# Four x tiles loaded at once, x and weights in alternation, LoRA's A kept in SBUF, and a second chunk multiplied 128 columns at a time, in a transformer layer on eight cores

## The chip, the cores and the metric

The kernel runs on the 8 cores of one Trainium2 chip. All cores run the same program, each on its own half of one of four sequences, with no communication. The metric is the device time of the slowest core in microseconds (us). A run is the median of several executions; one more execution was profiled.

## What is computed

One pre-norm transformer layer in float32, on x of shape (4, 2048, 4096). The kernel multiplies in bfloat16.

```python
x = x + attn(layernorm(x), wq, wk, wv, wo)
x = x + ffn(layernorm(x), gate, kernel, bias, lora_A, lora_B, lora_A_shared, lora_B_shared)
...
scores = jnp.einsum('bghqd,bhdk->bhqk', q, k) / jnp.sqrt(128.0)
scores = jax.nn.softmax(scores, axis=-1)
values = jnp.einsum('bhqk,bhkd->bhqd', scores, v)
...
out = x @ kernel + bias + (x @ A_eff.T) @ B_eff.T + (x @ A_shared.T) @ B_shared.T
```

There are 8 K and V heads of 128 and 4 Q heads for each. The scores sum over these four (index g), so the kernel adds the four Q weight slices of a head first and forms one Q per head.

A_eff and B_eff are one of 16 LoRA pairs of rank 32, picked by a one-hot gate per sequence; they are formed as gate-weighted sums.

## The kernel before, in words

**Tiles.** A core owns 1024 tokens (x_own) and needs K and V also of the other 1024 (x_oth). x comes in 16 tiles of 128 tokens by 4096, 2 MB each: t = 0 to 7 of x_oth, t = 8 to 15 of x_own. Each goes through layer norm 1 and a transposition, and lands in a chunk xc of 512 tokens: tiles 0 to 3 in chunk 0, 4 to 7 in chunk 1, 8 to 11 in chunk 2, 12 to 15 in chunk 3, which uses the same SBUF as chunk 0.

**One tile's way.** SP loads it into xb[t % 2] (L238), two buffers; from t = 2 on it waits until ScalarE has normalised tile t - 2 (`a_norm`, L237). VectorE computes statistics in `bn1` (8 instructions at L486, then L470 and L472), ScalarE takes the root (L300), VectorE the reciprocal and the product (`ln_scale`, L477, L479), ScalarE writes the normalised rows into the one buffer xtm (L304, `sqrt_norm`). TensorE transposes them, 32 blocks in four groups of 8 into psS (`ln_t`, L639), VectorE copies groups 0 and 1 to the chunk (`evac_lt1`, L495), ScalarE groups 2 and 3 (L314). ScalarE may overwrite xtm only when TensorE has transposed the tile before. VectorE's program reads, for t = 1 to 12,

```python
for t in range(1, 13):
    bn1(t)
    evac_lt1(t - 1)
    ln_scale(t)
```

so the copies of a tile stand behind the statistics of the next one.

**Groups.** K and V of x_oth are formed from 16 weight slices of 128 columns, K and V of head 0, K and V of head 1, and so on. The slices are read as float32 and cast to bfloat16 by DMAs on POOL's queue (`load_slice`, L862), into four ring buffers (a fifth comes later, on the memory of xtm). A group is one slice times one chunk of 512 tokens: 32 matmuls of 512 columns into one PSUM bank, psP0 or psP1 in turn (`proj_oth`, L645), copied out by ScalarE (`evac_oth`, L320 for K, L325 for V). V is transposed back four blocks at a time (`vt_oth`, L667) and copied again (L331). The order of the 32 groups is `oth_group`: groups 0 to 3 are slices 0 to 3 on chunk 0, groups 4 to 7 the same slices on chunk 1, then slices 4 to 13 with both chunks in turn, then slices 14 and 15 on chunk 0 (28, 29) and on chunk 1 (30, 31). A ring buffer is reloaded when the last group of its slice is done. `T_AFTER` says after which group which tile is transposed: tiles 4 to 7 after groups 0 to 3, tiles 8 to 11 after groups 9, 11, 13, 15; tiles 12 to 15 stand around the halves of groups 30 and 31.

**Own tokens.** Groups 32 on are K, V and Q of the own tokens, 6 per head, in quarters of 8 matmuls (`proj_own`), three quarters per step g of 64. `FIRST_HEAD` and `OTHER_HEADS` give the order of the six. Q's weights are four slices that POOL's DMAs add up in place (`add_wq`, L878 the first, L880 the accumulating ones, each in two halves, each waiting for the one before). In the first head POOL issues K, then Q's parts 0 and 1, then V (which waits for group 30), then Q's parts 2 and 3, then K of head 1. Between the quarters stand scores, transposes of P and P times V of the attention, from step g = 5 on.

**LoRA.** In steps 8 to 39 VectorE forms the gate-weighted sums of 32 pieces of 512 KB that SP loads into lraw (`lora`, L538 and L541), first A, then B, rounds each into lout, and SP stores them to DRAM (s_tmpa, s_tmpb). Before the last phase SP reads A back into A_cat in pieces of 32 elements (L281) and B into B_cat (L283); POOL reads the shared parts (L928, L929), A's also in pieces of 32 elements. A_cat lies on memory that is busy until then.

**The last phase** (kernel times the second layer norm's result, kerb slices on POOL's queue, `ker_quarter`, L814) begins with the first four token tiles; then come 64 matmuls with A_cat (L837) for both chunks, their copy Ax_bf (L462), and the products with B_cat (`lora_mm`, L820).

**Queues.** Every engine takes its instructions strictly in the order written, and a wait holds what stands behind it. SP issues x, LoRA pieces, x again, outputs; POOL issues all weights; ScalarE issues the loads of the residual in the last phase.

## Time and profile before

| | |
|---|---|
| runs shown | 1476.84, 1477.36, 1478.05 us |
| median | 1477.36 us |
| the profiled execution's own time | 1481.19 us |
| its span (core 6, the slowest) | 1479.6 us |
| spans of the eight cores | 1466.4 to 1479.6 us |
| mean granted TensorE clock of the cores | 0.973 to 0.984 |
| TensorE matmul busy | 1382.7 us (93%) |
| VectorE, ScalarE, POOL busy | 606.0, 369.5, 93.3 us |
| DMA | 231.54 MB, mean 156 GB/s |

A row of a timeline reads: start in us from the span's start, duration, engine, line of the kernel, operation, output <- inputs, how many instructions of the kind follow each other; in brackets the idle time of the engine before it and what ended it. PE is TensorE, ACT is ScalarE, DVE is VectorE. In a DMA row the last number is the time from issue to landing. The chain is the sequence of work that ended last. Matmuls are pipelined: the drain of the last one of a row (about 0.16 us) overlaps the next row.

### The profile page before, as it was taken

To read this page: it belongs to the slowest core of one execution; us is meant where nothing else is said; L and a number is where in the kernel's file an instruction comes from. 1 tells how busy PE (TensorE), PEld (TensorE's weight loads), DVE (VectorE), ACT (ScalarE), POOL (GpSimd) and SP (SyncE) were. 2 spreads that over 40 slices of the span, in tenths; PEclk is the share of its full clock that TensorE was granted. 3 is DMA by queue.
4 is the path that set the end of the run, shared out by engine and by line. 5 is a ranking of instruction groups with operands and counts; after the bars stand their busy time and mean duration, and the time that the engine had idled before them with its cause. 6 is when DMAs were issued, how large, how long until landed. Compare 5 with 4: busy or idle time off the path is not lost.

```text
span 1479.6 us, 20625 instructions; the slowest of 8 cores (1466.4 to 1479.6 us)
## 1 busy us (share of the span) xinstructions
PE 1382.7 (93%) x7936; PEld 701.2 (47%) x7936; DVE 606.0 (41%) x866; ACT 369.5 (25%) x385; POOL 93.3 (6%) x142
## 2 busy tenths in 40 slices
PE   1198999988999999999999999997999999999999
PEld 1144554444455555555555555553444444444443
DVE  3553241020566767765555696730311111111111
ACT  3352341142333333333333346450000000000000
POOL 0000000011110111101110000010000000000000
PEclk9599999998999999999999999998999999999999
DMA  8867674479998998979974547799977376485410
GB/s 212 213 201 182 145 193 113 80 146 152 143 177 157 180 165 160 179 135 144 144 118 70 143 171 232 295 193 219 191 193 159 106 177 135 122 186 117 117 57 36
DMA packets 56366, 231.54 MB, mean 156 GB/s; under 512 B 13840, under 2 KB 13840, under 8 KB 42768
## 3 DMA queue, kind: packets, MB, share of 16 engines
q0 software_dynamic: 23744, 109.59, 47.5%
q1 hardware_dynamic: 23312, 103.86, 20.4%
q10 hardware_dynamic: 9216, 16.78, 4.1%
q8 instruction: 67, 1.10, 0.3%
q14 instruction: 27, 0.22, 0.1%
HBM read 305.70 MB, written 34.08 MB: 230 GB/s over the span
## 4 chain that ended last, share of the span: by engine, by line
PE 84%; DMA 8%; DVE 4%; ACT 2%; issue 1%; DVEq 0%; SPq 0%; ACTq 0%; POOLq 0%
PE psP L645 35%; PE psS L814 15%; PE psP L814 7%; PE psP L787 5%; PE psT L730 4%; PE psS L717 4%; DMA xb<-x_oth 3%; PE psO L742 3%; PE psO L814 3%; PE psT L814 3%; DMA A_cat<-last 3%; DVE stats L486 2%; PE psS L639 2%; ACT xtm L304 2%; PE psS L837 1%
## 5 line engine op out<-in xcount | busy, mean ns | idle before, releaser
L645 PE MATMUL psP<-xc,ring 128*128 128x512 bf16 x2560 | 588.9, 381 | 17.8 <-DVE xc L495 17.8
L645 PEld LDWEIGHTS psP<-xc,ring 128*128 128x128 bf16 x2560 | 245.6, 98 | 290.1 <-issue 23.2
L814 PE MATMUL psS<-kerb,xn2c 128*128 128x512 bf16 x1024 | 226.6, 379 | 0.0
L516 DVE TENSOR_REDUCE asm<-psS 128x1 f32<-128x2048 f32 x64 | 146.5, 2289 | 102.8 <-PE psS L717 102.7
L386 ACT ACTIVATE P<-psS,asm 128x2048 bf16<-128x2048 f32 x64 | 125.9, 1967 | 170.3 <-DVE asm L516 148.9
L814 PEld LDWEIGHTS psS<-kerb,xn2c 128*128 128x128 bf16 x1024 | 97.6, 98 | 120.8 <-issue 7.5
L522 DVE COPY PT<-psT 128x1024 bf16<-128x1024 bf16 x128 | 88.3, 690 | 87.6 <-PE psT L730 87.5
L787 PE MATMUL psP<-wos,O_fm 128*128 128x512 bf16 x512 | 114.4, 379 | 0.3 <-DVE xr L566 0.3
L814 PE MATMUL psP<-kerb,xn2c 128*128 128x512 bf16 x512 | 113.6, 379 | 0.0
L486 DVE BATCH_NORM_STATS2 stats<-xb 128x6 f32<-128x512 f32 x128 | 77.5, 679 | 67.8 <-DMA xb<-x_oth 48.7
L622 DVE TENSOR_TENSOR res<-res,psS 128x512 f32<-128x512 f32 x32 | 22.0, 688 | 182.6 <-PE psS L820 182.6
L639 PE MATMUL psS<-idn,xtm 128*128 128x128 bf16 x512 | 40.8, 252 | 58.7 <-ACT xtm L304 58.3
L730 PEld LDWEIGHTS psT<-idn,P 128*128 128x128 bf16 x1024 | 67.2, 98 | 32.4 <-issue 5.8
L730 PE MATMUL psT<-idn,P 128*128 128x128 bf16 x1024 | 78.0, 219 | 3.1 <-DVE PT L522 3.1
L814 PEld LDWEIGHTS psP<-kerb,xn2c 128*128 128x128 bf16 x512 | 48.9, 98 | 59.8 <-issue 3.2
L787 PEld LDWEIGHTS psP<-wos,O_fm 128*128 128x128 bf16 x512 | 49.3, 98 | 56.7 <-issue 1.2
L614 DVE TENSOR_TENSOR res<-res,bias_sb 128x512 f32<-128x512 f32 x64 | 43.7, 684 | 64.7 <-DMA bias_sb<-bias_b 59.6
L639 PEld LDWEIGHTS psS<-idn,xtm 128*128 128x128 bf16 x512 | 38.2, 116 | 62.3 <-issue 61.1
L304 ACT ACTIVATE xtm<-xb,stats 128x4096 bf16<-128x4096 f32 x16 | 60.8, 3800 | 18.3 <-DVE stats L479 12.9
L880 POOL DMA_DIRECT2D ring<-wq x48 | 42.7, 896 | 253.8 <-DMA ring<-wq 248.6
L814 PE MATMUL psO<-kerb,xn2c 128*128 128x512 bf16 x256 | 57.1, 379 | 0.0
L814 PE MATMUL psT<-kerb,xn2c 128*128 128x512 bf16 x256 | 57.1, 379 | 0.0
(80 smaller groups left out, 872.6 us busy)
## 6 DMA issues: line engine op xcount, KB each, us to landing
ring<-wq POOLq DMA_DIRECT2D x64, 512.0 KB, 9.1
kerb<-ker POOLq DMA_DIRECT2D x32, 1024.0 KB, 20.1
xb<-x_oth SPq DMA_DIRECT2D x8, 2048.0 KB, 11.7
ring<-wk POOLq DMA_DIRECT2D x16, 1024.0 KB, 11.2
ring<-wv POOLq DMA_DIRECT2D x16, 1024.0 KB, 12.4
xb<-x_own SPq DMA_DIRECT2D x8, 2048.0 KB, 9.3
xr<-x_own SPq DMA_DIRECT2D x8, 2048.0 KB, 10.1
s_xnew<-xr SPq DMA_DIRECT2D x8, 2048.0 KB, 9.5
```

What stands on the lines that cost most here:

```text
L304: e.activation(dst, src, AF.Identity, scale=st(t, 4), bias=st(t, 5)).then_inc(a_norm, 1)
L386: e.activation(P[n % 2][:, :], psS[:, :], AF.Exp, bias=nmx[n % 2], accum_out=sexp[n % 2]).then_inc(a_exp, 1)
L486: op = e.bn_stats(st(t, 16 + 6 * k, 6), xb[t % 2][:, k * 512:(k + 1) * 512])
L516: e.tensor_reduce(nmx[n % 2], psS[:, :], AX.X, ALU.max, negate=True).then_inc(v_max, 1)
L522: e.tensor_copy(PT3[:, half * 8:(half + 1) * 8, (m % 2) * 128:(m % 2 + 1) * 128], psT3).then_inc(v_pt, 1)
L639: op = e.transpose(psL[:, g * 1024 + k * 128:g * 1024 + (k + 1) * 128], src[:, kc * 128:(kc + 1) * 128], idn[:, :])
L645: op = e.matmul(psP[gid % 2], w[:, kc * 128:(kc + 1) * 128], x[:, kc * CH:(kc + 1) * CH], start=(kc == 0), stop=(kc == NKC - 1))
L717: op = e.matmul(psS[:, c * 512:(c + 1) * 512], q, kk[:, (c % 2) * CH:(c % 2 + 1) * CH], start=True, stop=True)
L730: op = e.transpose(psTb[:, k * 128:(k + 1) * 128], P[m % 2][:, blk * 128:(blk + 1) * 128], idn[:, :])
L742: op = e.matmul(psO[:, 0:256], v[:, (blk % 8) * 128:(blk % 8 + 1) * 128], PT3[:, blk, :], start=(blk == 0), stop=(blk == 15))
L787: op = e.matmul(psP[w % 2], O_fm[:, hh * TOWN + qt * 128:hh * TOWN + (qt + 1) * 128], wos[cb][:, hh * 512:(hh + 1) * 512], start=(hh == 0) ...
L814: op = e.matmul(cbank[t], xt[:, kc * CH + (t % 4) * 128:kc * CH + (t % 4 + 1) * 128], kerb[j % 9][:, k * 512:(k + 1) * 512], start=(kc == ...
```

## The change

x gets four buffers for tiles 0 to 7 (two of them on the memory of chunk 2) and two afterwards. SP issues x0 to x3 at once; x4 waits for slice 1 to land, x5 for slice 2, x6 for x4, x7 for x5, x8 for x7. POOL's slices 0 to 2 wait for x3, slice 3 for x4. Normalised rows get a second buffer xtm1 for tiles up to 11. VectorE copies tiles 3 to 7 ahead of the next statistics. Groups 4 to 7 (slices 0 to 3 on chunk 1) are formed tile by tile: after the transposes of each of tiles 4 to 7 come 4 x 32 matmuls of 128 columns into four banks (psP0, psP1, psT, psO), and all four groups count as done with tile 7. Tiles 12 to 14 are transposed after groups 29, 30, 31, tile 15 in step g = 1 of the own tokens, and the first head's order becomes K0, V0, Q0, K1, V1, Q1. The scores of a head also wait for K1. A_cat gets memory of its own: VectorE rounds the sum of A straight into it, and the shared A, loaded as one more LoRA piece, is copied there at step 40. The store of A to DRAM and the two reads of A in the last phase go.

```diff
@@ -23,7 +23,7 @@
-FIRST_HEAD = [("K", 0), ("V", 0), ("K", 1), ("Q", 0), ("V", 1), ("Q", 1)]
+FIRST_HEAD = [("K", 0), ("V", 0), ("Q", 0), ("K", 1), ("V", 1), ("Q", 1)]
 OTHER_HEADS = [("K", 0), ("K", 1), ("Q", 0), ("V", 0), ("V", 1), ("Q", 1)]
@@ -50,7 +50,7 @@
 V_OTH = [gi for gi, (sl, c) in enumerate(OTH) if sl % 2]
-T_AFTER = {0: 4, 1: 5, 2: 6, 3: 7, 9: 8, 11: 9, 13: 10, 15: 11}
+T_AFTER = {9: (8,), 11: (9,), 13: (10,), 15: (11,), 29: (12,), 30: (13,), 31: (14,)}
...
@@ -118,9 +117,10 @@
     lout = sb("lout", [128, 1024], BF16, 62)
-    xb = [sb("xb0", [128, D], F32, 96), sb("xb1", [128, D], F32, 112)]
-    xtm = sb("xtm", [128, D], BF16, 128)
+    A_cat = sb("A_cat", [128, 2 * 1024], BF16, 203.5)
+
+    xb = [sb(f"xb{i}", [128, D], F32, off) for i, off in enumerate((96, 112, 64, 80))]
+    xtm = [sb("xtm0", [128, D], BF16, 128), sb("xtm1", [128, D], BF16, 192)]
...
@@ -153,12 +152,28 @@
     psOb = psO.bitcast(BF16)
+    qbank = [psP[0], psP[1], psT, psO]
     cbank = [psP[0], psP[1], psT, psO] + [psS[:, i * 512:(i + 1) * 512] for i in range(4)]
+    def x_buf(t):
+        return t % 4 if t < 8 else t % 2
+
+    def x_loads(t):
+        return t // 4 + 1 if t < 8 else (t - 8) // 2 + 3
+    def xtm_buf(t):
+        return xtm[t % 2 if t < 12 else 0]
+    def xtm_before(t):
+        return t - 2 if t <= 12 else t - 1
...
@@ -231,22 +245,27 @@
             for t in range(16):
                 src = x_oth if t < 8 else x_own
-                if t >= 2:
-                    e.wait_ge(a_norm, t - 1)
-                e.dma_start(out=xb[t % 2][:, :], in_=src[(t % 8) * 128:(t % 8 + 1) * 128, :]).then_inc(d_x[t % 2], 16)
+                if t >= 4:
+                    e.wait_ge(a_norm, t - 3 if t < 10 else t - 1)
+                if t in (4, 5):
+                    e.wait_ge(d_ring[t - 3], 16)
+                if t in (6, 7):
+                    e.wait_ge(d_x[t - 6], 32)
+                if t == 8:
+                    e.wait_ge(d_x[3], 32)
+                e.dma_start(out=xb[x_buf(t)][:, :], in_=src[(t % 8) * 128:(t % 8 + 1) * 128, :]).then_inc(d_x[x_buf(t)], 16)
             e.wait_ge(t_grp, 32)
-            for k in range(32):
+            for k in range(33):
                 if k >= 2:
                     e.wait_ge(v_lora, k - 1)
-                e.dma_start(out=lraw[k % 2][:, :], in_=(lat if k < 16 else lbt)[k % 16]).then_inc(d_lraw[k % 2], 16)
-                if k == 17:
-                    e.wait_ge(v_lout, 1)
-                    e.dma_start(out=s_tmpa, in_=lout[:, :]).then_inc(d_tmp[0], 16)
+                src = lat[k] if k < 16 else lbt[k - 16] if k < 32 else last
+                e.dma_start(out=lraw[k % 2][:, :], in_=src).then_inc(d_lraw[k % 2], 16)
             e.wait_ge(v_lout, 2)
-            e.dma_start(out=s_tmpb.rearrange("r (a c) -> (r a) c", a=4), in_=lout[:, :]).then_inc(d_tmp[1], 16)
+            e.dma_start(out=s_tmpb.rearrange("r (a c) -> (r a) c", a=4), in_=lout[:, :]).then_inc(d_tmp, 16)
@@ -277,9 +296,7 @@
             e.wait_ge(d_xnew[6], 16)
-            e.wait_ge(d_tmp[0], 16)
-            e.dma_start(out=A3[:, :, 0:32], in_=s_tmpa.rearrange("p (kc r) -> p kc r", r=32)).then_inc(d_acat[0], 16)
-            e.wait_ge(d_tmp[1], 16)
+            e.wait_ge(d_tmp, 16)
             e.dma_start(out=B_cat[0:32, :], in_=s_tmpb).then_inc(d_bcat[0], 16)
@@ -299,12 +316,12 @@
                 e.wait_ge(v_ln[t % 2], 5 * (t // 2) + 5)
-                if t >= 1:
-                    e.wait_ge(t_lt, 4 * t)
+                if 2 <= t < 16:
+                    e.wait_ge(t_lt, 4 * xtm_before(t) + 4)
                 e.activation(dst, src, AF.Identity, scale=st(t, 4), bias=st(t, 5)).then_inc(a_norm, 1)
-                sqrt_norm(t, xb[t % 2][:, :], xtm[:, :])
+                sqrt_norm(t, xb[x_buf(t)][:, :], xtm_buf(t)[:, :])
@@ -315,14 +332,15 @@
                 sl, c = OTH[gi]
+                src = qbank[sl] if 4 <= gi < 8 else psP[gi % 2]
                 e.wait_ge(t_grp, gi + 1)
                 if sl % 2 == 0:
-                    e.activation(Koth[sl // 2][:, c * CH:(c + 1) * CH], psP[gi % 2], AF.Copy).then_inc(a_grp, 1)
+                    e.activation(Koth[sl // 2][:, c * CH:(c + 1) * CH], src, AF.Copy).then_inc(a_grp, 1)
                         e.wait_ge(t_vt, k - 1)
-                    e.activation(vf[k % 2][:, :], psP[gi % 2], AF.Copy).then_inc(a_grp, 1)
+                    e.activation(vf[k % 2][:, :], src, AF.Copy).then_inc(a_grp, 1)
@@ -333,29 +351,39 @@
-            evac_lt1(0)
-            norm1(2)
-            evac_lt1(1)
-            norm1(3)
+            for t in (0, 1):
+                evac_lt1(t)
+                norm1(t + 2)
             evac_lt1(2)
             evac_lt1(3)
+            evac_oth(0)
+            evac_oth(1)
             norm1(4)
-            for gi in range(31):
+            evac_oth(2)
+            evac_vt_oth(1)
+            evac_oth(3)
+            evac_lt1(4)
+            evac_vt_oth(3)
+            for t in (5, 6, 7):
+                norm1(t)
+                evac_lt1(t)
+            norm1(8)
+            for gi in range(4, 32):
                 evac_oth(gi)
-                if gi >= 1 and gi - 1 in V_OTH:
+                if gi in (8, 9):
+                    evac_vt_oth(2 * gi - 11)
+                elif gi >= 11 and gi - 1 in V_OTH:
                     evac_vt_oth(gi - 1)
-                if gi in T_AFTER:
-                    evac_lt1(T_AFTER[gi])
-                    norm1(T_AFTER[gi] + 1)
-                if gi == 29:
-                    norm1(13)
-                    evac_lt1(12)
-                    norm1(14)
-                    evac_lt1(13)
-            norm1(15)
-            evac_lt1(14)
-            evac_lt1(15)
-            evac_oth(31)
+                if gi == 7:
+                    norm1(9)
+                elif gi in (9, 11, 13):
+                    evac_lt1(T_AFTER[gi][0])
+                    norm1(T_AFTER[gi][0] + 2)
+                elif gi == 15:
+                    evac_lt1(11)
+                elif gi in (29, 30, 31):
+                    norm1(gi - 16)
+                    evac_lt1(gi - 17)
@@ -393,6 +421,8 @@
+                if g == 1:
+                    evac_lt1(15)
             def bn1(t):
-                e.wait_ge(d_x[t % 2], 16 * (t // 2 + 1))
+                e.wait_ge(d_x[x_buf(t)], 16 * x_loads(t))
...
@@ -496,19 +526,20 @@
             ln_scale(0)
-            for t in range(1, 13):
-                bn1(t)
-                evac_lt1(t - 1)
+            for t in range(1, 16):
+                if 4 <= t <= 8:
+                    evac_lt1(t - 1)
+                if 10 <= t <= 13:
+                    evac_lt1(t - 2)
+                if t != 14:
+                    bn1(t)
+                if t == 13:
+                    bn1(14)
                 ln_scale(t)
-            bn1(13)
-            bn1(14)
-            ln_scale(13)
-            evac_lt1(12)
-            ln_scale(14)
-            evac_lt1(13)
-            bn1(15)
-            evac_lt1(14)
-            ln_scale(15)
+                if t <= 3:
+                    evac_lt1(t - 1)
+                if t >= 13:
+                    evac_lt1(t - 1)
             evac_lt1(15)
@@ -542,9 +573,10 @@
                     e.wait_ge(v_lora, k + 1)
-                    if k == 31:
-                        e.wait_ge(d_tmp[0], 16)
-                    e.tensor_copy(lout[:, :], lacc[:, :]).then_inc(v_lout, 1)
+                    if k == 15:
+                        e.tensor_copy(A3[:, :, 0:32], lacc.rearrange("p (kc r) -> p kc r", r=32)).then_inc(v_lout, 1)
+                    else:
+                        e.tensor_copy(lout[:, :], lacc[:, :]).then_inc(v_lout, 1)
@@ -558,6 +590,9 @@
                     lora(g - 8)
+                if g == 40:
+                    e.wait_ge(d_lraw[0], 16 * 17)
+                    e.tensor_copy(A3[:, :, 32:64], lraw[0].rearrange("p (kc r) -> p kc r", r=32)).then_inc(v_lout, 1)
@@ -669,22 +704,34 @@
             for t in range(4):
-                ln_t(t, xtm)
-            for gi in range(30):
+                ln_t(t, xtm_buf(t))
+            for gi in range(4):
                 proj_oth(gi, range(32))
-                if gi >= 1 and gi - 1 in V_OTH:
+            vt_oth(1)
+            for t in range(4, 8):
+                ln_t(t, xtm_buf(t))
+                if t == 4:
+                    vt_oth(3)
+                    e.wait_ge(a_grp, 4)
+                    e.wait_ge(a_vt, 2)
+                e.wait_ge(v_lt, 2 * t + 2)
+                e.wait_ge(a_lt, 2 * t + 2)
+                cols = slice((t - 4) * 128, (t - 3) * 128)
+                for sl in range(4):
+                    for kc in range(NKC):
+                        x0 = kc * CH + cols.start
+                        op = e.matmul(qbank[sl][:, cols], ring[sl][:, kc * 128:(kc + 1) * 128],
+                                      xc[1][:, x0:x0 + 128], start=(kc == 0), stop=(kc == NKC - 1))
+                    if t == 7:
+                        op.then_inc(t_grp, 1)
+            for gi in range(8, 32):
+                proj_oth(gi, range(32))
+                if gi in (8, 9):
+                    vt_oth(2 * gi - 11)
+                elif gi >= 11 and gi - 1 in V_OTH:
                     vt_oth(gi - 1)
-                if gi in T_AFTER:
-                    ln_t(T_AFTER[gi], xtm)
-            ln_t(12, xtm)
-            proj_oth(30, range(16))
-            ln_t(13, xtm)
-            proj_oth(30, range(16, 32))
-            vt_oth(29)
-            ln_t(14, xtm)
-            proj_oth(31, range(16))
-            ln_t(15, xtm)
-            proj_oth(31, range(16, 32))
+                for t in T_AFTER.get(gi, ()):
+                    ln_t(t, xtm_buf(t))
@@ -705,7 +752,7 @@
                 h, i = divmod(n, 8)
-                e.wait_ge(a_grp, own_group(h, "Q", i // 4) + 1)
+                e.wait_ge(a_grp, max(own_group(h, "Q", i // 4), own_group(h, "K", 1)) + 1)
                 if n == 0:
@@ -760,6 +807,8 @@
                     vt_oth(31)
+                if g == 1:
+                    ln_t(15, xtm_buf(15))
                 if n >= 3 and n % 2 == 1:
@@ -829,8 +878,7 @@
                     ln_t(23, x2tm)
-            e.wait_ge(d_acat[0], 16)
-            e.wait_ge(d_acat[1], 16)
+            e.wait_ge(v_lout, 3)
             e.wait_ge(a_lt, 64)
@@ -881,9 +929,9 @@
                 if n == 0:
-                    e.wait_ge(d_x[1], 16)
-                if n == 1:
-                    e.wait_ge(d_x[1], 32)
+                    e.wait_ge(d_x[3], 16)
+                if n == 3:
+                    e.wait_ge(d_x[0], 32)
                 load_slice(n, (wv if n % 2 else wk)[n // 2])
-                    e.dma_start(out=A3[:, :, 32:64], in_=last.rearrange("p (kc r) -> p kc r", r=32)).then_inc(d_acat[1], 16)
                     e.dma_start(out=B_cat[32:64, :], in_=lbst).then_inc(d_bcat[1], 16)
```

## Rows read from the trace of the kernel before

**Rows 1.** the page, busy tenths in 40 slices of 37 us

```profile
PE   1198999988999999999999999997999999999999
```

**Rows 2.** waits, 0 to 130 us: total us, times, longest

```profile
PE psS L639 <- ACT xtm L304: 49.0, 5, 24.7
```

**Rows 3.** timeline, 0 to 190 us: start, us, engine, line, what, idle before

```profile
12.91 4.84 DVE L486 BATCH_NORM_STATS2 stats<-xb 128x6 f32<-128x512 f32 x8 [12.91 <-DMA xb<-x_oth]
...
19.47 0.67 POOL L862 DMA_DIRECT2D ring<-wk  x1 [18.77 <-DMA xb<-x_oth]
...
20.57 4.83 DVE L486 BATCH_NORM_STATS2 stats<-xb 128x6 f32<-128x512 f32 x8
...
20.75 3.80 ACT L304 ACTIVATE xtm<-xb,stats 128x4096 bf16<-128x4096 f32 x1 [0.68 <-DVE stats L479]
...
26.23 0.20 ACT L300 ACTIVATE stats<-stats 128x1 f32<-128x1 f32 x1 [1.68 <-DVE stats L472]
...
75.09 8.79 PE L645 MATMUL psP<-xc,ring 128*128 128x512 bf16 x32 [14.90 <-DVE xc L495]
...
83.72 1.95 PE L639 MATMUL psS<-idn,xtm 128*128 128x128 bf16 x32
...
85.32 1.94 ACT L314 ACTIVATE xc<-psS 128x1024 bf16<-128x1024 bf16 x2 [0.74 <-PE psS L639]
...
85.39 1.29 DVE L495 COPY xc<-psS 128x1024 bf16<-128x1024 bf16 x2
...
142.14 13.98 PE L645 MATMUL psP<-xc,ring 128*128 128x512 bf16 x64
```

**Rows 4.** chain that ended last, 0 to 420 us: start, us, what

```profile
48.72 19.14 DMA xb<-x_oth
...
163.25 1.79 PE psS L639 x32
```

**Rows 5.** DMA issues of single slices, windows at 43, 44.5 and 128 us

```profile
ring<-wv POOLq DMA_DIRECT2D x1, 1024.0 KB, 10.7
...
ring<-wk POOLq DMA_DIRECT2D x1, 1024.0 KB, 23.6
ring<-wv POOLq DMA_DIRECT2D x1, 1024.0 KB, 34.9
...
ring<-wk POOLq DMA_DIRECT2D x1, 1024.0 KB, 10.1
```

**Rows 6.** windows of 1 us: engines, then granted clock, DMA share, GB/s

```profile
113.00:114.00 1.00, 1.00 (x11) 1.00 (x11) 1.00 (x3) 0.13 (x1) 0.00 (x0) 0.50 0.00 0
```

**Rows 7.** timeline of core 7, TensorE alone

```profile
111.37 1.95 PE L639 MATMUL psS<-idn,xtm 128*128 128x128 bf16 x32 [1.66 <-ACT xtm L304]
```

**Rows 8.** timeline, 310 to 352 us, and 975 to 1019 us

```profile
310.60 1.95 PE L639 MATMUL psS<-idn,xtm 128*128 128x128 bf16 x32
...
323.02 0.55 POOL L862 DMA_DIRECT2D ring<-wv  x1 [14.92 <-PE psP L645]
...
337.11 3.57 PE L639 MATMUL psS<-idn,xtm 128*128 128x128 bf16 x32 [8.16 <-ACT xtm L304]
...
346.36 26.06 PE L645 MATMUL psP<-xc,ring 128*128 128x512 bf16 x120
...
351.11 0.53 POOL L878 DMA_DIRECT2D ring<-wq  x1 [3.87 <-DMA ring<-wq]
...
975.23 0.51 POOL L929 DMA_DIRECT2D B_cat<-lbst  x1
...
1019.05 16.47 PE L837 MATMUL psS<-xn2c,A_cat 128*64 128x512 bf16 x64 [10.64 <-DMA A_cat<-last]
```

**Rows 9.** chain that ended last, 300 to 360 us and 980 to 1040 us

```profile
316.52 9.02 DMA xb<-x_own
...
973.53 45.20 DMA A_cat<-last
```

**Rows 10.** DMA issue of B_cat's second half, KB, us to landing

```profile
B_cat<-lbst POOLq DMA_DIRECT2D x1, 256.0 KB, 44.1
```

More of the change, by code:

```diff
@@ L103, in build_nc @@
     s_xnew = nc.dram_tensor("s_xnew", [TOWN, D], F32, kind="Internal").ap()
-    s_tmpa = nc.dram_tensor("s_tmpa", [128, 1024], BF16, kind="Internal").ap()
     s_tmpb = nc.dram_tensor("s_tmpb", [32, D], BF16, kind="Internal").ap()
@@ L143, in build_nc @@
     kerb = [sb(f"kerb{i}", [128, D], BF16, off) for i, off in enumerate((192, 168, 176, 184, 50, 136, 128, 144, 160))]
-    A_cat = sb("A_cat", [128, 2 * 1024], BF16, 96)
     B_cat = sb("B_cat", [64, D], BF16, 100)
@@ L183, in build_nc @@
         d_gate = sem("d_gate")
-        d_x = [sem("d_x0"), sem("d_x1")]
+        d_x = [sem(f"d_x{i}") for i in range(4)]
         d_ring = [sem(f"d_ring{i}") for i in range(5)]
@@ L187, in build_nc @@
         d_lraw = [sem("d_lraw0"), sem("d_lraw1")]
-        d_tmp = [sem("d_tmpa"), sem("d_tmpb")]
+        d_tmp = sem("d_tmp")
         d_wos = [sem(f"d_wos{i}") for i in range(8)]
@@ L192, in build_nc @@
         d_ker = [sem(f"d_ker{i}") for i in range(9)]
-        d_acat = [sem("d_acat0"), sem("d_acat1")]
         d_bcat = [sem("d_bcat0"), sem("d_bcat1")]
@@ L485, in bn1 @@
                 for k in range(8):
-                    op = e.bn_stats(st(t, 16 + 6 * k, 6), xb[t % 2][:, k * 512:(k + 1) * 512])
+                    op = e.bn_stats(st(t, 16 + 6 * k, 6), xb[x_buf(t)][:, k * 512:(k + 1) * 512])
                 op.then_inc(v_ln[t % 2], 1)
```

## The prediction

> Names used here: x0 to x15 are the x tiles in order of loading, s0, s1, ... the K and V weight slices, group n is the n-th product of a slice with one chunk of x.
>
> **What bounds it now.** I read the busy shares in 40 slices first: TensorE is at 9 or more nearly throughout, except the first two slices (75 us), one around 110 us, one around 335 us and one around 1010 us [rows 1]. The matmul rate elsewhere isn't touched by the change, so those three holes are all there is to win. Then the waits of the first 130 us: TensorE waits 49.0 us for ScalarE's normalised rows [rows 2]. The timeline shows why [rows 3]. x0 lands at 12.8 us and x1 at 18.7, but only two x buffers exist. Group 0 starts at 75.09, after 14.90 us of idleness, waiting for VectorE's copy of x3: VectorE takes its orders in turn, and the statistics of x4 stand ahead of that copy. x4 came at 67.9, 19.14 us after its issue [rows 4], because it shares the DMA engines with s1, s2, s3. The hole at 335 us is x15, loaded only when x13's normalisation frees its buffer [rows 8, 9]. The one at 1010 is a DMA of LoRA's A, 45.20 us long [rows 9].
>
> **Part 1, the start.** Loads: x0 to x3 are issued together. x1 landed 5.9 us behind x0 [rows 3], so I put x2 at 24.6 and x3 at 30.5. That assumes that the tiles land one after another. Layer norm: VectorE now sets the pace. One tile costs from the start of statistics to the normalisation 6.55 us (x1: 5.66 from 20.57 to the root at 26.23, then 0.9 for root, reciprocal and product, the copies standing between in the old order left out), and with the 1.3 us of copies of the tile before about 7.7 per tile. From 12.9, with one table load (the gap to 20.75), x3 is normalised at 46.4 and its transposes, at half clock 3.6 us, and copies are done at 51.3. The x loads hide in this: x3 is asked for at 36. Group 0 starts at 51.5, not 75.1. At half clock at first it takes 8.8, groups 1 and 2 6.9 each: TensorE reaches group 3 at 74.1.
>
> Slices: s0, s1, s2 now wait for x3 (30.7). One slice almost alone takes 10.7 (s1). s1, s2 and x4 together were in 24.3 us after 43.6, 8.1 each; s3 took 11.8 more beside x5, 5.9 each [rows 4, 5]. I take 7.2 a transfer: s0 at 41.4, s1 at 48.6 (then x4 is issued), s2 about 58, x4 about 62. s3 waits for x4 on POOL's queue and shares the engines with x5 and x6: 62 plus two transfers is 77. So group 3 starts 2.9 us late, at 77, and costs 6.9 plus 1.9, since after such a gap the clock starts at half: after 2.7 us of idleness at 110 the granted clock read 0.50, which is 1.2 GHz [rows 6], and on a core with a gap of 1.66 us the transposes kept 1.95 us, full speed [rows 7]. The transposes of x4 start at T4 = 86. With s3 on time it would be 81.3, with s3 at 82 it would be 89.
>
> Second chunk: the 4 groups are now done as 4 x tiles of 512 matmuls in all, 128 columns each. No 128-column product of this kind is in the trace. The nearest row is the transposes, each with its own weight load: 32 in 1.79 us, 0.056 us each [rows 4]; the far end is the 512-column pace, 0.216 (64 in 13.98 us with the drain of the last, at 142.14). I take 0.056: 7.16 us per tile, 28.6 in all against 27.6 before, 1 us of extra work. But each tile now waits for its own path. Statistics of tile t+1 stand on VectorE behind the copies of tile t, so the second buffer for normalised rows doesn't overlap them. From the start of one tile's transposes: copies done at 2.1 (85.39 plus 1.3 in the old trace), statistics to normalisation 6.55, normalisation 3.80, 0.2 to TensorE: 12.65 per tile. TensorE's own share is 1.8 transposes, products from 3.65 (ScalarE's two copies end at 87.26, for transposes begun at 83.72), 7.16 more: 10.8, less than 12.65. x5, x6 and x7 (about 70, 78, 85) are early. x7's transposes start at 86 + 38 = 124. The first slice's last quarter ends 3.65 + 1.8 later, 129.5. Only then may s4 overwrite s0; in the kernel before, s4 was issued at 128.6. It lands 10.1 us later [rows 5], at 139.8, and the gap costs 1.9 of clock: group 8 runs as if from 141.7. Before, it began at 149.05 (142.14 plus one group) [rows 3]. **Gain 7.4 us.** Most of the 23 us won at group 0 goes to this chain and to s4.
>
> What else is queued there: evacuations of groups 4 to 7 stand on ScalarE behind x8's normalisation (until about 136); s4's landing hides them, and without that cover they would hold group 8 until 138. SP's new waits (s1, s2, x4, x5, x7 landed) hold back only x loads that VectorE wants 10 us or more later. s5 to s7 are issued within 6 us of s4, sooner than the pace of 13.8 us per slice needs.
>
> **Part 2, x12 to x15.** Before, from x12's transposes (310.60) to group 32's first quarter done (346.36 less 0.2), TensorE had 22.9 us of work (4 transposes of 1.79, 72 products of 0.216, 0.2) in 35.5, the largest gap 8.16 us and the last transposes slow (3.57) [rows 8]. Now x12 to x14 have buffers in time and x15's transposes come one quarter into the own chunk; x15 (9.02 us to land [rows 9]) is asked for 6 us after x12's transposes start, is normalised at about +26 and transposed near +27.5 instead of +26.5: about 1 us is lost. But the first head's Q comes as third product, not fourth. Its accumulated load was complete at 351.11, 28 us after V's issue at 323.02 [rows 8]; V's issue follows group 30, +9.4 now, so Q is there at +37.5 and wanted at about +36.5. V itself lands some 9 us before it's wanted. The same point (group 34) would have come at +47.8 in the old order of products. **Gain 10.3 us**, of which a slow Q could take 5 back. Head 1's Q follows on the same queue; I cost it at nothing, since the rest of head 0's products and scores on TensorE covers it; without that cover it would hold head 1's third product.
>
> **Part 3, LoRA's A.** The wait of 10.64 us before L837 goes, and so do its slow first matmuls: 64 took 16.47 where 0.216 each gives 13.8, so 2.65 [rows 8]. **Gain 13.3 us** on this core. Next in line is B_cat's second half: issued at 975.2, it landed after 44.1 us, at 1019.3, behind A's small pieces [rows 8, 10]. It is wanted at about 1022.8 (1008.4, where the 10.64 us begin, plus 13.8 and 0.6 for the copy), so even with no relief it is hidden. The extra 512 KB load and one more copy of 1024 columns on VectorE (under 1.5 us, by the 1.29 for two copies) lie in the attention part, where TensorE is at 9 and more; the two gathers and the store of A go.
>
> **Sum.** 7.4 + 10.3 + 13.3 = 31.0 off the profiled execution's 1481.2 (span 1479.6), which is 1450. The median shown, 1477.4, is 3.8 lower; 1477.4 less 31 is 1446. Bounds: part 1 from 3 to 17, part 2 from 5 to 12, part 3 from 8 (cores other than the slowest waited less) to 13.3: 1435 to 1461.
>
> **Rivals.**
> (a) The clock stays at half in the second chunk's stage. Each tile has two gaps of about 1.8 us around 1.8 us of transposes; 1.66 kept the clock, 2.7 lost it. At half speed a tile costs 5.5 to its products and 14.3 for them, 19.8: x7's transposes at 145.4, s4 at 164.6, group 8 as from 166.5, a loss of 17.4. With parts 2 and 3: 1471. Chance 0.12. Against it: the 7.16 us of dense products in every turn.
> (b) The four x tiles share the engines evenly and all land at about 31. Then group 0 starts near 69.6, x4's transposes at 99.4, group 8 as from 155: a loss of 6, 1460. For it: s2 and x4, in flight together, landed within 0.3 us of each other. Against it: x0 and x1 were issued together and landed 5.9 us apart. Chance 0.10.
> (c) Slower than before: weight loads aren't hidden behind 128 columns. The profile gives a load 98 ns; if it stood bare before 56 ns of product, a matmul would take 0.154, a tile's products 19.7, x7's transposes would start at 156, group 8 as from 176.8: 27.7 lost against 23.6 won, 1481.5. It decides from 0.144 us per matmul on. At the far end of 0.216 it is 1507. The transposes' 0.056 speak against it. Chance 0.04.
> (d) Part 1 gives more, if s3 is on time and the clock holds: group 8 as from 135, 1439. Chance 0.14.
>
> To (c): the Trainium skill ("TensorE: Matmul & The Clock Gate", section "Back-to-back issue gap") says that a stream of weight loads and matmuls at 128 columns sustains about 81 ns each, as both set the spacing. By it a tile's products would take 10.4 us, TensorE would bind at 14.05 a tile, and the sum would be about 5 us smaller, 1451. The trace's pairs at 0.056 don't bear it out.
>
> **How the numbers follow.** Forecast 1446 with 0.58 for its own range, (a) 0.12, (b) 0.10, (c) 0.04, (d) 0.14, 0.02 for a stall that I don't see which cancels the gain. A measurement of this kernel can tell about 0.2% from no change (3 us). Slower is (c) and half of the rest (0.05), same the other half and 0.01 of (a) (0.02), faster what remains (0.93). The range 1433 to 1467 holds the forecast, (b), (d) and a milder (a), with the clock lost in one or two of the turns; it leaves out the full (a), (c) and the rest.
>
> **What would show it.** Right: group 0 near 51, group 3 waiting for s3 near 77, transposes of x4 to x7 some 12.7 us apart with TensorE at full clock, group 8 waiting for s4 near 140, no gap over 2 us from group 29 to group 34, and L837 directly behind L814. Wrong: 128-column products spaced well over 0.056, half clock between 86 and 135, x0 landing after 20, or a wait for Q or B_cat in the place of x15 or A.

## The result and the profile after

The changed kernel takes **1464.1 us** (median of 4 runs, 1463.6 to 1466.5) against 1477.4 (1476.8 to 1478.1): ratio 0.9913, 95% interval 0.9896 to 0.9930. It is faster by 13.3 us. The forecast was 31, so the size was wrong, and the measured time lies inside the range only near its slow end. In some executions the cores of one die ran at a lower granted clock and took longer: times below are medians of the others, and s3_free's trace is read on cores 0 to 5 only.

The profiled execution took 1463.6 us, its span is 1462.1. First the cores, span and mean granted clock of each:

```profile
core 0: 1450.9 us, clock 0.988
core 1: 1461.6 us, clock 0.988
...
core 4: 1462.1 us, clock 0.986
core 5: 1453.2 us, clock 0.987
...
```

One core of each pair (0 and 1, 2 and 3, ...) is 8 to 11 us behind the other here. Which one it is changes from one execution to the next. The time is that of a late one. Core 4 is read below unless another is named.

The busy tenths of TensorE, in 40 slices of 37 us, answer to [rows 1]:

```profile
PE   1776999998999999999999999999999999999999
```

The holes of before at 335 and at 1010 us are gone from this view. The start is reshaped rather than filled: 1, 7, 7, 6 where 1, 1, 9, 8 stood. The waits of TensorE to 150 us answer to [rows 2] (columns as there):

```profile
PE psS L674 <- ACT xtm L321: 39.3, 6, 24.5
PE psP L680 <- DMA ring<-wv: 6.9, 1, 6.9
PE psP L680 <- DMA ring<-wk: 5.7, 1, 5.7
```

Two waits are new: one for slice s3 (wv) and one for s4 (wk). TensorE's timeline shows their places and answers to [rows 3]:

```profile
51.05 23.09 PE L680 MATMUL psP<-xc,ring 128*128 128x512 bf16 x96 [1.33 <-ACT xc L331]
81.06 9.63 PE L680 MATMUL psP<-xc,ring 128*128 128x512 bf16 x32 [6.92 <-DMA ring<-wv]
...
90.75 1.95 PE L674 MATMUL psS<-idn,xtm 128*128 128x128 bf16 x32
...
95.16 5.36 PE L723 MATMUL psP<-xc,ring 128*128 128x128 bf16 x64 [2.24 <-ACT voth L349]
...
103.93 1.95 PE L674 MATMUL psS<-idn,xtm 128*128 128x128 bf16 x32
107.62 3.73 PE L723 MATMUL psP<-xc,ring 128*128 128x128 bf16 x64 [1.73 <-ACT xc L331]
...
129.09 1.95 PE L674 MATMUL psS<-idn,xtm 128*128 128x128 bf16 x32 [1.59 <-ACT xtm L321]
```

Group 0 starts at 51.05, 24 us earlier than before. Group 3 then waits 6.92 us for s3, the transposes of x4 come at 90.75, and each further tile takes 12.58 us. The chain that ended last (start, us, what) names what sets these times:

```profile
32.76 17.13 DMA ring<-wv
49.95 12.28 DMA xb<-x_oth
62.77 17.84 DMA ring<-wv
...
118.51 4.76 DVE stats L516 x8
125.03 3.81 ACT xtm L321
...
135.25 10.05 DMA ring<-wk
145.76 9.70 PE psP L680 x32
...
320.66 22.84 DMA ring<-wq
344.03 7.96 DMA ring<-wq
```

It runs through transfers (s1, x4, s3), then through VectorE's statistics and ScalarE's normalisation once per tile, then s4. Group 8 starts at 145.76 and takes 9.70 us where 6.91 is full speed: it runs as if from 148.55, and before it began at 149.05. So **of the 24 us won at group 0, half a microsecond is left at group 8 on this core**. On core 0, one of the early ones, s4 was issued 3 us sooner (132.06) and landed faster (7.6 us after its issue, not 10.1). The wait that ended last there was that for ScalarE's copies of groups 4 to 7, and group 8 ran as if from 141.75. Its timeline:

```profile
140.29 8.54 PE L680 MATMUL psP<-xc,ring 128*128 128x512 bf16 x31 [3.41 <-ACT vf L343]
148.66 0.39 PE L702 MATMUL psT<-idn,vf 128*128 128x128 bf16 x4
```

The clock, in windows (columns as in [rows 6]):

```profile
148.00:149.00 1.00, 1.00 (x4) 0.29 (x2) 0.00 (x0) 0.00 (x0) 0.00 (x0) 0.50 0.80 229
100.00:129.00 29.00, 22.45 (x393) 21.84 (x391) 13.88 (x28) 14.96 (x9) 0.00 (x0) 1.00 0.19 74
```

The granted clock is 1.00 (2.4 GHz) all through the chunk of 128-column products, gaps of 1.59 to 1.73 us included, and 0.50 (1.2 GHz) after the gap of 5.69. Around x12 to x15 and at LoRA's A the timeline answers to [rows 8]:

```profile
310.17 1.95 PE L674 MATMUL psS<-idn,xtm 128*128 128x128 bf16 x32
...
319.58 0.55 POOL L910 DMA_DIRECT2D ring<-wv  x1 [11.29 <-PE psP L680]
...
328.02 0.90 SPq L266 DMA_DIRECT2D lraw<-lat  x2
...
352.33 15.66 PE L680 MATMUL psP<-xc,ring 128*128 128x512 bf16 x64 [5.21 <-DMA ring<-wq]
...
369.04 0.59 PE L764 MATMUL psS<-koth,qown 128*128 128x512 bf16 x2 [1.05 <-ACT kown L395]
...
1003.95 14.00 PE L885 MATMUL psS<-xn2c,A_cat 128*64 128x512 bf16 x64
```

x15 is waited for 1 us at most, but Q comes late and TensorE idles 5.21 us for it. Before L885 (the old L837) there is no wait.

I cut every profile at three marks: the transposes of x12, the first score product (L764 here), the end. "Rest" is from the scores to the end. Means over the 8 cores (6 for s3_free), worked out from their timelines, with the largest core where it matters:

| kernel | x12 at | x12 to scores | rest | rest, largest |
|---|---|---|---|---|
| before | 308.8 | 62.7 | 1100.7 | 1106.1 |
| after | 306.5 | 57.3 | 1092.8 | 1093.4 |
| after, again | 308.1 | 58.0 | 1093.2 | 1095.0 |
| part 3 alone | 308.8 | 62.6 | 1093.0 | 1094.1 |
| parts 3 and 2 | 309.6 | 58.2 | 1092.8 | 1093.7 |
| part 1 alone | 309.3 | 61.8 | 1099.5 | 1105.4 |
| 512 columns | 324.5 | 58.2 | 1092.7 | 1093.5 |
| statistics first | 303.4 | 57.3 | 1093.1 | 1094.5 |
| s3 with s0 to s2 | 297.1 | 57.9 | 1092.9 | 1093.5 |
| Q fourth | 307.1 | 51.5 | 1092.8 | 1094.3 |
| LoRA pieces late | 307.4 | 54.3 | 1092.6 | 1092.9 |
| four together | 294.1 | 51.3 | 1092.6 | 1093.1 |
| s4 in a spare buffer too | 295.2 | 51.5 | 1094.1 | 1096.7 |

From the slowest core of before (core 6: 310.60, 62.9, 1106.1) to that of after (core 4: 310.17, 58.9, 1093.1) the three stages gave 0.4, 4.0 and 13.0 us: 17.5 in the profiled executions. Of these, 3.8 lie in the profiled execution of before being above its median.

### The profile page after: what moved, and what is told of

It is laid out like the page before. It is cut to its first block, busy times and chain, and to the rows that moved or that the text cites. A ratio compares the mean times of both kernels' runs of the same rounds, so it can differ in the third digit from the quotient of the medians.

```text
span 1462.1 us, 21386 instructions; the slowest of 8 cores (1450.9 to 1462.1 us)
## 1 busy us (share of the span) xinstructions
PE 1385.3 (95%) x8320; PEld 715.8 (49%) x8320; DVE 606.4 (41%) x867; ACT 369.6 (25%) x385; POOL 91.6 (6%) x141
## 4 chain that ended last, share of the span: by engine, by line
PE 86%; DMA 9%; DVE 2%; issue 1%; ACT 1%; SPq 0%; POOL 0%; DVEq 0%; ACTq 0%; POOLq 0%
PE psP L680 33%; PE psS L863 15%; PE psP L863 8%; PE psP L836 6%; PE psT L777 4%; PE psT L863 4%; PE psO L863 4%; PE psS L764 4%; PE psO L789 3%; DMA xb<-x_oth 3%; DMA ring<-wv 2%; DMA ring<-wq 2%; PE psS L674 2%; PE psS L885 1%; PE psS L869 1%
## 5 line engine op out<-in xcount | busy, mean ns | idle before, releaser
L680 PE MATMUL psP<-xc,ring 128*128 128x512 bf16 x2432 | 566.0, 383 | 19.1 <-DMA ring<-wv 6.9
L680 PEld LDWEIGHTS psP<-xc,ring 128*128 128x128 bf16 x2432 | 234.2, 99 | 282.0 <-issue 32.5
L516 DVE BATCH_NORM_STATS2 stats<-xb 128x6 f32<-128x512 f32 x128 | 77.4, 677 | 31.5 <-DMA xb<-x_oth 26.3
L777 PEld LDWEIGHTS psT<-idn,P 128*128 128x128 bf16 x1024 | 67.2, 98 | 32.4 <-issue 5.8
L674 PE MATMUL psS<-idn,xtm 128*128 128x128 bf16 x512 | 37.2, 240 | 40.5 <-ACT xtm L321 40.3
L525 DVE COPY xc<-psS 128x1024 bf16<-128x1024 bf16 x32 | 20.7, 685 | 89.8 <-PE psS L674 89.8
## 6 DMA issues: line engine op xcount, KB each, us to landing
ring<-wk POOLq DMA_DIRECT2D x16, 1024.0 KB, 10.3
```

What stands on the lines that cost most here:

```text
L516: op = e.bn_stats(st(t, 16 + 6 * k, 6), xb[x_buf(t)][:, k * 512:(k + 1) * 512])
L674: op = e.transpose(psL[:, g * 1024 + k * 128:g * 1024 + (k + 1) * 128], src[:, kc * 128:(kc + 1) * 128], idn[:, :])
L680: op = e.matmul(psP[gid % 2], w[:, kc * 128:(kc + 1) * 128], x[:, kc * CH:(kc + 1) * CH], start=(kc == 0), stop=(kc == NKC - 1))
L777: op = e.transpose(psTb[:, k * 128:(k + 1) * 128], P[m % 2][:, blk * 128:(blk + 1) * 128], idn[:, :])
```

## The experiments

Each "ratio" is to the kernel before on the same chip, with its 95% interval. The runs were made on several chips, on which the kernel before took 1476.3 to 1480.3 us, so kernels are compared by their ratios and by the marks above rather than by their times.

### The parts one by one

**a_only**: the kernel before with part 3 alone (A_cat at 203.5 KiB, A's copy by VectorE, no scratch, no gather).

```diff
-    A_cat = sb("A_cat", [128, 2 * 1024], BF16, 96)
+    A_cat = sb("A_cat", [128, 2 * 1024], BF16, 203.5)
...
+                    if k == 15:
+                        e.tensor_copy(A3[:, :, 0:32], lacc.rearrange("p (kc r) -> p kc r", r=32)).then_inc(v_lout, 1)
```

> The kernel before with LoRA's A in SBUF and nothing else of the change. My theory: the last phase gives what it was priced at, 10 to 13 us on the core that was slowest, so 1465 to 1468 us, nearly all that the whole change brought (1464.1). Rival: the gathers of A also slowed other work of the last phase or the cores share their DMA time, and it gives under 6 us (1472 or more), the rest of the gain having come from the start. The wait before the A matmuls (10.64 us) should be gone in either.

Measured: 1468.7, ratio 0.9929 (0.9889 to 0.9968): about 10 us by the ratio, 8 by the medians (1468.7 against 1476.8). The rest falls by 7.7 on the mean core and by 12.0 on the largest. Before, the wait for A differed from core to core (0 to 10.64 us), so a core that is late for another reason gains less.

**a_and_x12**, and once more as **a_and_x12_again**: part 3 and the new order of x12 to x15 with Q third, with the old start.

```diff
-FIRST_HEAD = [("K", 0), ("V", 0), ("K", 1), ("Q", 0), ("V", 1), ("Q", 1)]
+FIRST_HEAD = [("K", 0), ("V", 0), ("Q", 0), ("K", 1), ("V", 1), ("Q", 1)]
...
+                if gi >= 29:
+                    ln_t(gi - 17, xtm)
...
+                if g == 1:
+                    ln_t(15, xtm)
```

> The kernel before with A in SBUF and the new handling of tiles 12 to 15 with the new order of the first head, but the old start. My theory: this part gives 4 to 6 us (Q late by some 5), so 1460 to 1463 us, as fast as the whole change or faster: the new start adds nothing on the slowest core. Rival: the new start brings the 7 us that I forecast and this part little, then this is 1467 or more.

> As a_and_x12, measured again since its runs scattered too much to give a number. By its trace on the undisturbed cores the first scores come at 370 at the latest (369 in the changed kernel): 1461 to 1465 us, the same as the whole change within 0.2%. If the new start is worth 7 us, 1470.

The first measurement scattered too much to tell anything (0.9876, 0.9691 to 1.0061). The second: 1466.2, ratio 0.9912 (0.9898 to 0.9927). **after_again** ran beside it:

> The changed kernel itself on the same chip as the three others, as their yardstick: 1463 to 1466 us.

1468.1, ratio 0.9923 (0.9908 to 0.9937). Both times are above what was expected, but so is that of the kernel before on this chip (1480.3). So parts 3 and 2 alone give what the whole change gives: the new start adds nothing that the times can tell.

**start_only**: part 1 alone, on the kernel before.

```diff
-    xb = [sb("xb0", [128, D], F32, 96), sb("xb1", [128, D], F32, 112)]
-    xtm = sb("xtm", [128, D], BF16, 128)
+    xb = [sb(f"xb{i}", [128, D], F32, off) for i, off in enumerate((96, 112, 64, 80))]
+    xtm = [sb("xtm0", [128, D], BF16, 128), sb("xtm1", [128, D], BF16, 192)]
...
```

> The kernel before with the new start alone (four x tiles at once, alternation, second chunk by 128 columns), tiles 12 to 15, the first head and LoRA's A as before. My theory: the 23 us won at group 0 are spent on slice 3 (some 7 with the half clock), on the chain per tile and on s4's landing; group 8 runs as if from 148, so 1473 to 1478 us, within 0.3% of before. Rival: the start gives the 7 us of my forecast: 1468 to 1471.

1478.8 against 1480.3, ratio 0.9989 (0.9980 to 0.9999): a gain of 1.5 us (0.1 to 3.0 by the interval), where the forecast had 7.4. x12 comes at 309.3, 308.8 before. The wait for s3 is there again, up to 10.77 us on the slowest core:

```profile
83.05 9.05 PE L688 MATMUL psP<-xc,ring 128*128 128x512 bf16 x32 [10.77 <-DMA ring<-wv]
```

### What eats the start

**s3_free**: s3 is issued with s0 to s2 instead of behind x4.

```diff
-                if n == 3:
-                    e.wait_ge(d_x[0], 32)
```

> The changed kernel with slice 3 issued with slices 0 to 2, not behind x4. My theory: group 3 no longer waits (6.9 us and the half clock behind it go), the transposes of x4 start near 82 instead of 90.8, all that follows moves with them: 1455 to 1458 us. Rival: the slice takes its DMA time from x4 and the gain is lost at x4's transposes: 1462 or more.

1456.4, ratio 0.9841, with a wide interval (0.9708 to 0.9974), as one of the four executions took 1472.9. In its profile cores 0 to 5 ended at 1441.0 to 1452.8, where those of after had 1450.9 to 1462.1. TensorE's timeline on core 0:

```profile
50.59 27.57 PE L680 MATMUL psP<-xc,ring 128*128 128x512 bf16 x125 [1.79 <-ACT xc L331]
...
78.22 1.95 PE L674 MATMUL psS<-idn,xtm 128*128 128x128 bf16 x32
...
91.32 1.95 PE L674 MATMUL psS<-idn,xtm 128*128 128x128 bf16 x32
...
131.40 8.01 PE L680 MATMUL psP<-xc,ring 128*128 128x512 bf16 x31 [3.93 <-ACT vf L343]
```

Groups 0 to 3 run through without a gap, x4's transposes come at 78.2 instead of 87.6 on that core, and group 8 at 131.4 instead of 140.3. s3 does take time from x4, as the rival said: x4 landed at 65.5 instead of 60.0 on that core. But it was still in time (VectorE began its statistics at 65.7). On core 4, a late one, x4's transposes waited 0.2 us for it, so nothing is left to give there. The wait of s3 for x4 was thus loss alone, and it is passed on nearly in full: 9.4 us at x4's transposes, 8.9 at group 8, 9.4 at x12 on the mean of these six cores.

**stats_first**: on VectorE the statistics of x5, x6, x7 go ahead of the copies of the tile before them.

```diff
-                if 4 <= t <= 8:
+                if t in (4, 8):
                     evac_lt1(t - 1)
...
+                if 5 <= t <= 7:
+                    evac_lt1(t - 1)
                 ln_scale(t)
```

> The changed kernel with VectorE doing the statistics of tiles 5, 6, 7 ahead of the copies of the tile before. My theory: the 12.6 us from the transposes of one tile to the next are VectorE's and ScalarE's chain; without it TensorE sets the pace at 10.8, and group 8 comes 5 to 6 us earlier: 1458 to 1460 us. Rival: x tiles or TensorE's own work set the pace: no change (1463 to 1465).

1459.5, ratio 0.9889 (0.9866 to 0.9911). The timeline of core 1:

```profile
103.31 1.95 PE L676 MATMUL psS<-idn,xtm 128*128 128x128 bf16 x32
...
114.13 1.95 PE L676 MATMUL psS<-idn,xtm 128*128 128x128 bf16 x32
...
124.96 1.95 PE L676 MATMUL psS<-idn,xtm 128*128 128x128 bf16 x32
...
141.63 8.67 PE L682 MATMUL psP<-xc,ring 128*128 128x512 bf16 x27 [5.68 <-DMA ring<-wk]
```

The tiles come 10.8 us apart, not 12.6, and the gap before each tile's transposes is gone: TensorE's own share (10.8, as the prediction had it) binds now. Twice 1.8 us are won, not three times, since TensorE bound the first turn already; x12 comes 3.1 us earlier on the mean core. By the ratios, 3.5 us, the intervals of this and of after still overlap; the trace is the stronger evidence. That it was VectorE's order and not x's landing that set 12.6 is shown by this.

**cols_512**: groups 4 to 7 as 512 columns, once x7 is there.

```diff
-                src = qbank[sl] if 4 <= gi < 8 else psP[gi % 2]
+                src = psP[gi % 2]
...
-            for gi in range(8, 32):
+            for gi in range(4, 32):
                 proj_oth(gi, range(32))
```

> The changed kernel with groups 4 to 7 formed as before, 512 columns at a time after tile 7 is transposed. My theory: the pace in the stage is that of VectorE's and ScalarE's work per tile (12.6 us), TensorE would only wait for it and do 28 us of products afterwards: group 8 some 14 us later, 1474 to 1480 us. Rival: the 128-column products with their repeated weight loads and waits are what ate the gain; then this is no slower than the changed kernel, 1464 or less.

1481.9, ratio 1.0066 (1.0021 to 1.0110): slower than before. Of its eight executions six took 1480.3 to 1482.6 and two 1499; those of before on this chip took 1473.1 to 1478.1. TensorE's timeline on core 0:

```profile
105.02 3.57 PE L674 MATMUL psS<-idn,xtm 128*128 128x128 bf16 x32 [10.40 <-ACT xtm L321]
...
131.48 3.57 PE L674 MATMUL psS<-idn,xtm 128*128 128x128 bf16 x32 [9.66 <-ACT xtm L321]
```

The chain keeps its pace without the products, 13.2 us a tile at half clock, and the 28 us of products come behind it. x12 is 16 to 18 us later than in after. So the 128-column form is what lets the start break even at all: it fills the chain's idle time, and the chain is the limit.

### What holds Q

**q_fourth**: Q is the fourth product again, all else as in after.

```diff
-FIRST_HEAD = [("K", 0), ("V", 0), ("Q", 0), ("K", 1), ("V", 1), ("Q", 1)]
+FIRST_HEAD = [("K", 0), ("V", 0), ("K", 1), ("Q", 0), ("V", 1), ("Q", 1)]
```

> The changed kernel with the old order of the first head (K0, V0, K1, Q0, V1, Q1). My theory: the wait for Q's accumulated weights (5.2 us before group 34 on the slowest core) goes, as Q is wanted 6.9 us later and K1's tiles 12 to 15 are ready: 1458 to 1460 us, no wait over 1 us between groups 31 and 36. Rival: K1, now third, waits for tile 15 instead, and nothing is won (1463 to 1465).

1459.2, ratio 0.9884 (0.9865 to 0.9904); here too, and for the next run, the interval overlaps that of after, and the trace tells more. No wait for Q is left on any core, and x12 to the scores falls from 57.3 to 51.5 us. The slowest core's timeline, 318 to 365 us:

```profile
339.34 3.49 PE L674 MATMUL psS<-idn,xtm 128*128 128x128 bf16 x32 [2.18 <-ACT xtm L321]
342.88 20.67 PE L680 MATMUL psP<-xc,ring 128*128 128x512 bf16 x94
```

Only 2.18 us for x15 stay (up to 1.6 on the other cores), and the transposes behind them took 3.49 us, where 1.95 is full speed. So the new order of x12 to x15 by itself is worth 11.2 us of this stage (62.7 to 51.5), about what was forecast for part 2, and moving Q forward takes 5.8 of them back.

**lraw_late**: LoRA's first pieces wait for group 35 instead of 31.

```diff
-            e.wait_ge(t_grp, 32)
+            e.wait_ge(t_grp, 36)
```

> The changed kernel with the first LoRA pieces loaded four groups later. The third accumulation of Q's weights took up to 22.8 us after its issue instead of 18 in the kernel before, with the LoRA pieces (issued at 328 instead of 344.7) and x15 beside it. If the LoRA pieces are to blame, Q is complete 2 to 4 us earlier: 1460 to 1462 us. If x15 and V are, nothing moves: 1463 to 1465 and the wait stays above 4 us.

1460.1, ratio 0.9893 (0.9870 to 0.9915). Q stays third, and the wait is 1.6 to 3.0 us where after has 2.7 to 5.5:

```profile
350.47 13.97 PE L680 MATMUL psP<-xc,ring 128*128 128x512 bf16 x64 [2.69 <-DMA ring<-wq]
```

The stage falls by 3.0 us, half of what q_fourth gives; the clock holds on this core too (64 products in 13.97, in after 15.66). In after the two 512 KB pieces were issued at 328.02, in the middle of Q's accumulating loads. In the kernel before they came near the end of them:

```profile
344.65 1.18 SPq L244 DMA_DIRECT2D lraw<-lat  x2
```

From V's issue to Q complete it took 28.1 us before, 30.6 in after, 28.9 here (means of eight cores). So the pieces made up 1.7 of the 2.5 us by which Q's load got slower. The rest may be x15: in after it was in flight for 6.1 us past V's issue, before for 1.9. That was not tested.

### Together

**combo**: the four edits above (s3_free, stats_first, q_fourth, lraw_late) in one kernel.

> The changed kernel with slice 3 free, statistics first, the old order of the first head and late LoRA pieces together. If the stalls are independent they add up: 8 (slice 3) + 5 (statistics) + 5 (Q) = 18 us, 1445 to 1449 us. If the earlier stage only runs into s4's landing or into the DMA load of head 1, half of it: 1452 to 1456.

1443.9 (1442.9 to 1446.1), ratio 0.9784 (0.9764 to 0.9803), 32 us less than before by the ratio and better than both kernels. x12 comes at 294.1, 12 to 14 us earlier than in after. The stalls add up: s3_free won 9.4 us to x12 and stats_first 3.1, together 12.5, and here it is 12.4. From x12 to the scores it is 51.3, as with Q fourth alone (51.5), so late LoRA pieces give nothing more once Q has slack. On the slowest core:

```profile
51.07 29.80 PE L682 MATMUL psP<-xc,ring 128*128 128x512 bf16 x128 [1.33 <-ACT xc L331]
...
133.61 8.77 PE L682 MATMUL psP<-xc,ring 128*128 128x512 bf16 x32 [6.89 <-DMA ring<-wk]
```

What is left of the start's stall is s4's wait for its ring buffer, 6.89 us.

**s4_spare**: combo, with s4 in a buffer of its own that is loaded once x7 has landed, with ScalarE's evacuations of groups 4 to 7 ahead of x8's normalisation, and with the wait for the transposed V moved behind the second slice of x4's columns.

```diff
-    return n % 4 if n < 16 else (n - 16) % 5
+    return 5 if n == 4 else n % 4 if n < 16 else (n - 16) % 5
...
-            norm1(8)
             for gi in range(4, 32):
...
+                if gi == 7:
+                    norm1(8)
...
-                    e.wait_ge(a_vt, 2)
...
+                    if sl == 2 and t == 4:
+                        e.wait_ge(a_vt, 2)
```

> The combination (1443.9 us) with slice 4 in a buffer of its own on memory that is free until group 16, loaded once x7 is in, with ScalarE's evacuations of groups 4 to 7 ahead of x8's normalisation, and with the wait for the transposed V put before the third slice of tile 4. My theory: of the stage only s4's landing is left in front of group 8 (3.6 to 6.9 us idle, then half clock, 2.6 us more); with it gone 6 to 9 us are won: 1435 to 1438 us. Rival: the earlier load delays x8 or slice 5, or ScalarE's queue holds group 8 all the same: 1441 or more.

A miss: 1444.5 against 1480.3, ratio 0.9764 (0.9750 to 0.9778), which overlaps combo's interval; 6 to 9 us were expected, and 3 came by the ratios, none by the marks in the table. The timeline of the slowest core, 125 to 175 us:

```profile
142.64 13.98 PE L683 MATMUL psP<-xc,ring 128*128 128x512 bf16 x64
162.81 0.58 PE L705 MATMUL psT<-idn,vf 128*128 128x128 bf16 x4 [6.19 <-ACT vf L343]
```

and its ScalarE:

```profile
157.33 0.20 ACT L317 ACTIVATE stats<-stats 128x1 f32<-128x1 f32 x1 [12.94 <-DVE stats L503]
158.27 3.80 ACT L321 ACTIVATE xtm<-xb,stats 128x4096 bf16<-128x4096 f32 x1 [0.74 <-DVE stats L510]
161.98 1.06 ACT L343 ACTIVATE vf<-psP 128x512 bf16<-128x512 f32 x2
```

and VectorE's:

```profile
151.66 4.84 DVE L517 BATCH_NORM_STATS2 stats<-xb 128x6 f32<-128x512 f32 x8 [8.80 <-DMA xb<-x_own]
```

The wait before group 8 is gone, as meant. But ScalarE now sits 12.94 us waiting for the statistics of the next x tile (x10) with V's evacuation queued behind, and TensorE loses 6.19 us a little later. x12 is at 295.2, no earlier than in combo. The stall was moved to an engine's queue, not removed. x10 landed late for the new pace: VectorE waited 8.80 us for its DMA. Its issue (in one row with x11's) here, and in combo:

```profile
132.21 6.74 SPq L259 DMA_DIRECT2D xb<-x_own  x2
128.14 6.89 SPq L259 DMA_DIRECT2D xb<-x_own  x2
```

In both it took 19.3 us to land, so s4's early load, done by 109.3, did not slow it. x10 is issued when x8 is normalised, and the same edit had put that behind the evacuations, 4 us later. Had it been issued as in combo, it would still have been some 5 us late for VectorE (an estimate: 8.8 less 4).

## Why the prediction was wrong

**The bound** was read correctly: three holes, all that was won came out of them, and group 3's wait for s3 and, on the late cores, group 8's for s4 stand where they were expected. Not all of the mechanism held: a wait for Q in the place of x15 was named as a sign of being wrong, and it came (5.21 us). Two rivals fell by their own marks. The tiles did not land together (x0 at 12.6, x3 at 31.5), and the clock held at 1.00 through the second chunk. The slow rival fell too: weight loads did not stand bare. 32 products of 128 columns took 1.79 us, 0.056 each. The Trainium skill ("TensorE: Matmul & The Clock Gate", section "Back-to-back issue gap") gives about 81 ns for such a stream. The trace does not agree: it is 56 ns here, and the measurement decides.

**Part 1, forecast 7.4, measured 0.4 on the slowest core** (start_only: 1.5; with the other parts: none). This is the first step that failed: the terms for s3's transfer and for the clock behind its gap were too small.

- Group 0 at 51.05 (51.5), x4 landed at 62.2 (62), s1 at 49.9 (48.6): right.
- "62 plus two transfers is 77" for s3: it landed at 80.6. It took 17.84 us from its issue, beside x5 (landed 69.8) and x6 (81.1), while I gave it 7.2 for each of two transfers. Its gap of 6.92 us then cost 2.7 of clock (9.63 against 6.91), where I took 1.9. So x4's transposes came at 90.75, not 86: 4.75 us.
- "12.65 per tile": 12.58, right, except for the first turn, 13.18 (a wait of 2.24 for V's transposes on ScalarE, then 64 products in 5.36 instead of 3.73).
- s4 issued at 135.25 (129.5), landed in 10.05 (10.3), group 8 0.46 later, and 2.8 us lost to half clock (1.9): as if from 148.55, not 141.7. The misses add up: 5.75 - 0.25 + 0.46 + 0.9 = 6.9.

Core 0, one of the four early ones, ran group 8 as if from 141.75, the forecast's number. That is in part luck: the last wait there was ScalarE's queue, which the prediction had put behind s4. The time is that of the slowest of eight, and my terms had no allowance for a partner that gets its transfers later. The bounds of 3 to 17 were too narrow below: the nearest row for a slice in a crowd was 34.9 us from issue to landing [rows 5], and I divided it by the number of transfers instead of keeping it as an end.

**Part 2, forecast 10.3, measured 4.0** on the slowest core, 5.4 on the mean. x15 was no longer late, as forecast, and V's issue came +9.41 after x12's transposes (+9.4). This is the second step that failed. "28 us after V's issue" for Q was taken over from before, where the LoRA pieces were issued only in its last 6 us. It took 32.4 on this core (319.58 to 351.98), 4.4 more, and the gap cost 1.9 of clock. q_fourth and lraw_late show both causes: the change made Q third, and it let SP reach the LoRA loads at 328.02. "A slow Q could take 5 back" was in the text, as a bound; it was the likely case, since the two terms (wanted at +36.5, ready at +37.5) left no slack.

**Part 3, forecast 13.3, measured 13.0** on the slowest core's rest, but 8 to 10 by the times of a_only. It is right for that core, and B_cat is nowhere waited for. The difference is the choice of core: the core with the longest wait for A was taken, but others of before had 0 to 8 us of it, and the mean core won 7.7.

**The sum** was made on one execution that lay 3.8 us above its median, and I subtracted the whole 31 from the median. The extra probably lay in the very waits that the change takes away (the largest rest of before was 1106.1, the mean 1100.7), so a part of it could not be won twice. That is not shown, as the other executions of before have no trace.

## What to carry to other kernels

Work that starts 24 us earlier is worth only what the next dependency lets through. Follow it to the first resource that must be returned (here ring buffer s0 for s4) and price every transfer on that path as landing beside all that is in flight then, with the clock lost after each gap.

Loads that follow a moved event (a count of groups, here) move with it, into whatever transfers are there; check them as closely as the loads that were meant to move. When the time is that of the slowest of eight cores, make the sum on several cores, and for a wait that is removed take its mean over the cores as the low end.

## What the hardware showed that was not expected

- The two cores of a pair were served unevenly under the same program. In after one core of each pair got s0 8.0 to 8.7 us after its issue and the other after 10.2 to 10.5; for s4 it was 7.6 to 8.0 and 10.1 to 10.4, and the wait for Q was 2.7 to 4.1 us and 4.9 to 5.5. The ends lay 8 to 11 us apart in after, 5 to 12 in before. The late core changed from one execution to the next; why was not looked into.
- The length of a gap did not decide the clock by itself. Gaps of 1.59 to 1.73 us, two in each turn of 12.6 us, left the granted clock at 1.00. A gap of 2.18 us in q_fourth was followed by half clock (transposes in 3.49), one of 2.69 us in lraw_late was not (64 products in 13.97). In after, the gaps of 5.1 to 8.6 us were each followed by it, at a cost of 1.4 to 2.9 us by the granted clock.
- In after a 1 MB slice took 7.6 to 10.4 us to land at s4's place, 14.9 to 17.2 at s1's (beside s0 and s2) and 17.3 to 18.1 at s3's (beside two x tiles), over the eight cores.
